# Down projections of 34 expert passes in three products of split operands, with the rows' low parts made on GpSimd

**Profiler page.** The page is one execution under the profiler, slowest core; times in us unless marked ns, Lnnn a source line. Parts: engine busy times, 40 slices in busy tenths (PEclk is TensorE's granted clock), DMA queues, the critical chain, the costliest instruction groups (busy, mean ns, idle before and its releaser), DMA issues.

```text
span 3043.5 us, 44659 instructions
## 1 busy us (share of the span) xinstructions
PE 2780.9 (91%) x16824; PEld 2352.3 (77%) x16824; DVE 1930.9 (63%) x4541; ACT 1310.9 (43%) x2160; POOL 182.7 (6%) x234
## 2 busy tenths in 40 slices
PE   5999999878887999999998788979999999999999
PEld 4788899656665888788886566658887878889998
DVE  5555444578676688878454686775988884543443
ACT  3456455454232434343443442234343434455554
POOL 1000000110022000000101110130000000000000
PEclk9899999899897999999999898989999999999999
DMA  2000112000010111101110000002010110011111
GB/s 89 28 29 29 42 42 85 4 1 1 25 34 20 70 35 42 35 28 49 35 41 1 15 1 19 29 18 77 28 35 28 42 49 22 17 60 50 42 49 42
DMA packets 33807, 105.87 MB, mean 35 GB/s; under 512 B 4220, under 2 KB 8931, under 8 KB 33213
## 3 DMA queue, kind: packets, MB, share of 16 engines
q1 hardware_dynamic: 33597, 103.02, 10.3%
HBM read 100.91 MB, written 2.10 MB: 34 GB/s over the span
## 4 chain that ended last, share of the span: by engine, by line
PE 69%; DVE 23%; issue 4%; ACT 3%; POOL 1%; SPq 0%; DMA 0%; DVEq 0%; ACTq 0%; POOLq 0%
PE wide L1108 12%; PE wide L1109 12%; PE wide L1110 11%; PE wide L1523 10%; PE bank L1123 5%; PE bank L1108 4%; PE bank L1110 3%; PE bank L1109 3%; DVE tiny L2190 2%; PE wide L1420 2%; DVE P L2434 2%; DVE MASK L2435 2%; DVE MASK L2441 1%; DVE P L2443 1%; PE bank L1608 1%
## 5 line engine op out<-in xcount | busy, mean ns | idle before, releaser
L1843 ACT ACTIVATE H_raw<-wide,cols 128x512 f32<-128x512 f32 x544 | 373.6, 688 | 860.0 <-PE wide L1110 859.2
L1523 PE MATMUL wide<-W_raw,H_raw 128*128 128x256 f32 x2176 | 520.9, 383 | 21.8 <-DVE X L2305 21.8
L1108 PE MATMUL wide<-XT_hi,W_hi 128*128 128x512 f32 x1088 | 477.0, 438 | 4.5 <-ACT H_raw L1843 2.2
L1523 PEld LDWEIGHTS wide<-W_raw,H_raw 128*128 128x128 f32 x2176 | 411.9, 191 | 87.0 <-issue 25.2
L1109 PE MATMUL wide<-XT_lo,W_hi 128*128 128x512 f32 x1088 | 430.8, 396 | 0.0
L1110 PE MATMUL wide<-XT_hi,W_lo 128*128 128x512 f32 x1088 | 429.0, 394 | 0.0
L2298 DVE TENSOR_TENSOR H_lo<-H_raw,H_hi 128x512 fp32r<-128x512 f32 x272 | 188.4, 693 | 242.6 <-ACT H_hi L1846 240.9
L1108 PE MATMUL wide<-W_hi,H_hi 128*128 128x256 f32 x1088 | 312.3, 287 | 2.9 <-DVE X L2305 2.9
L1109 PE MATMUL wide<-W_lo,H_hi 128*128 128x256 f32 x1088 | 311.7, 287 | 0.0
L1110 PE MATMUL wide<-W_hi,H_lo 128*128 128x256 f32 x1088 | 311.7, 287 | 0.0
L1110 PEld LDWEIGHTS wide<-XT_hi,W_lo 128*128 128x128 f32 x1088 | 206.5, 190 | 47.8
(11 more groups left out here) (294 smaller groups left out, 4988.3 us busy)
## 6 DMA issues: line engine op xcount, KB each, us to landing
W_raw<-in_blocks SPq DMA_DIRECT2D x136, 512.0 KB, 3.5
V_raw<-in_blocks SPq DMA_DIRECT2D x37, 512.0 KB, 3.6
X<-in_x SPq DMA_DIRECT2D x4, 512.0 KB, 6.7
V_whole<-in_up_embed SPq DMA_DIRECT2D x2, 1024.0 KB, 4.8
out<-X SPq DMA_DIRECT2D x4, 512.0 KB, 4.0
P<-in_ctxw SPq DMA_DIRECT2D x5, 256.0 KB, 5.5
rows<-in_rows SPq DMA_DIRECT2D x1, 1024.0 KB, 5.1
P<-in_ctxw SPq DMA_DIRECT2D x5, 128.0 KB, 7.0
```

What stands on the lines that cost most here:

```text
L1108: e.matmul(out, lh, rh, start=first, stop=False, skip_group_check=True)
L1523: m = e.matmul(out, raw[:, i * P:(i + 1) * P], j.wd[f // 4].hold.it[2][:, f % 4 * D:(f % 4 + 1) * D], start=f == 0 and i % 2 == 0, stop=f ...
L1843: e.activation(raw[:, :], j.ups[p].it[:, :], ACT.Gelu, bias=bias).then_inc(j.gelu[p][0], 1)
```

**Starting point.**

| what | value |
|---|---|
| time, median of 3 runs | 3036.5 us (3034.3 to 3040.74) |
| profiled execution, its own time | 3045.7 us |
| its span | 3043.5 us, mean granted clock 0.955 |
| busy PE / DVE / ACT / POOL | 2780.9 / 1930.9 / 1310.9 / 182.7 us |
| chain that ended last | PE 69%, DVE 23%, issue 4%, ACT 3%, POOL 1% |
| H_lo on DVE, 128x512 (L2298) | x272, mean 693 ns |
| W_lo on DVE, 128x1024 (L2040) | x102, mean 1224 ns |
| H_hi on ACT, 128x512 (L1846) | x272, mean 632 ns |
| W_hi on ACT, 128x1024 (L1670) | mean 1049 ns in 1064 to 1400 us |
| adds of two SBUF tiles on POOL, 128x256 | x96 in four lines, means 742 to 848 ns |
| DVE in 1064 to 1400 us: the largest lines with both inputs in SBUF | 178 us of the 336 us |
| plain down projection (L1523) in 1064 to 1400 us | x682 records, eight to an H row |

**Reference program.**

```python
def _L3_ffn_ref(x, W1, b1, W2, b2, Wr, br):
    ...                                    # weights: softmax over the top 2 of 8 logits
    h = jax.nn.gelu(jnp.einsum('td,edh->eth', xf, W1) + b1[:, None, :], approximate=False)
    expert_out = jnp.einsum('eth,ehd->etd', h, W2) + b2[:, None, :]
    out = jnp.einsum('etd,te->td', expert_out, weights)
...
def _L2_ffn_ref(hidden_states, Wg, bg, Wu, bu, Wd, bd, Wq, keys, down_embed, up_embed):
    ...
    sim = jnp.einsum('btphn,hkpn->pbthk', q, keys)
    sc, ix = jax.lax.top_k(sim, KPH)
    ...                                    # 8 x 8 sums, the best 8 of them, a gather of 1024 small experts
    experts_states = jnp.einsum('bthk,bthkd->btd', w, ue)
    mlp = jax.nn.silu(hidden_states @ Wg + bg) * (hidden_states @ Wu + bu) @ Wd + bd
    return mlp + experts_states
```

**Patch.** The jobs of the two plain groups are no longer plain but `aside`. Their down weights are now split as those of the other groups are (hi by ScalarE, lo by VectorE, once for the two chunks), ScalarE also writes the high part of each H row, and the down projection is three matmuls of split operands in place of one plain one. The low part of these H rows, a 128x512 subtraction of two SBUF tiles, is made by POOL; in the other two groups it stays with VectorE. The order of the jobs and the buffers are the same.

```diff
     def expert(layer, b, e, at, pace=1.0):
...
-        plain = (layer, b) in ((0, 1), (3, 0))
+        aside = (layer, b) in ((0, 1), (3, 0))
...
-            job = Job("weight", 3, name=name, big=True, plain=plain and name[2] == "d")
+            job = Job("weight", 3, name=name, big=True)
...
-            job = Job("expert", 24, layer=layer, b=b, item=e, c=c, final=e == n - 1, plain=plain)
+            job = Job("expert", 24, layer=layer, b=b, item=e, c=c, final=e == n - 1, aside=aside)
...
                 if not j.plain:
-                    j.lo.append(raised("h_lo"))
+                    j.lo.append(raised("h_lo_aside" if j.aside else "h_lo"))
...
                 elif kind == "expert":
-                    if p in range(8, 16) and not j.plain:
+                    if p in range(8, 16) and not j.plain and not j.aside:
                         hh, hl, raw = j.hs[p - 8].it[0:3]
                         e.wait_ge(*j.hi[p - 8])
                         e.tensor_tensor(hl[:, :], raw[:, :], hh[:, :].bitcast(F32), ALU.subtract).then_inc(j.lo[p - 8][0], 1)
...
         def gpsimd(e):
...
+                elif kind == "expert":
+                    if p in range(8, 16) and j.aside:
+                        hh, hl, raw = j.hs[p - 8].it[0:3]
+                        e.wait_ge(*j.hi[p - 8])
+                        e.tensor_tensor(hl[:, :], raw[:, :], hh[:, :].bitcast(F32), ALU.subtract).then_inc(j.lo[p - 8][0], 1)
```

More of the change, by code:

```diff
@@ L86, in __init__ @@
     def __init__(self, kind, phases, tile=0, c=0, b=0, layer=0, key=0, item=0, h=0, name="", gain=None, second=False,
-                 big=False, whole=False, final=False, plain=False):
+                 big=False, whole=False, final=False, plain=False, aside=False):
         self.kind, self.phases, self.tile, self.c, self.b, self.layer, self.key = kind, phases, tile, c, b, layer, key
         self.item, self.h, self.name, self.gain, self.second = item, h, name, gain, second
-        self.big, self.whole, self.final, self.plain = big, whole, final, plain
+        self.big, self.whole, self.final, self.plain, self.aside = big, whole, final, plain, aside
 class Signals:
```

**Outcome.** Slower: a run takes 5.2% more time than it did.

| | before | changed |
|---|---|---|
| time, median | 3036.6 us (4 runs, 3034.3 to 3040.7) | 3195.6 us (4 runs, 3192.0 to 3199.8) |
| ratio | | 1.0522, 95% interval 1.0504 to 1.0541 |
| profiled span | 3043.5 us | 3195.6 us |
| PE busy / not busy | 2780.9 / 262.6 us | 2754.5 / 441.1 us |
| DVE busy | 1930.9 us | 2123.1 us |

The account below looks back on a forecast made before the run. PE set the pace before; VectorE was to become the limit in the product keys. 3036.5 + 47 for VectorE's excess - 20 saved outside these stretches + 10 of waits gave about 3073 us, range 2985 to 3125 us.

Parts of the forecast that it names:

- VectorE gets 34 W_lo splits (the low parts of the down weights) and 0.7 us per subtraction of POOL: In a 152 us product-key window, VectorE's 129 us grows by 6 us of W_lo and 27 us of contention to 162 us.
- VectorE becomes the limit and costs the part by which its work exceeds the window, 47 us, plus 10 us of waits: In the product keys, VectorE exceeds the 152 us window by 6% of some 775 us, +47 us; PE's waits add 10 us.
- The split form saves PE 79 us, of which 20 us outside the product keys are kept: Down projections: PE saves 0.29 us for each of 272 H rows, 79 us; the 70 rows outside product keys save 20 us.
- If POOL's subtractions cost VectorE only 0.3 us each, the time is 2985 us: Strongest other side, product keys: VectorE needs about 147 us per window, most of PE's saving stays, time about 2985 us.

**Why the prediction missed: the direction and the contention were right, the size was a quarter.**

**The main cause of the outcome.** POOL's 272 subtractions of SBUF tiles, put beside VectorE's product keys, hold VectorE up, and PE waits for VectorE. With the subtractions left out (the third matmul takes the high part again) the changed kernel took 3058.3 us, with them 3195.6: 137 of the 159 us. Of these, 111 us are time in which PE has no work and 26 us are PE's matmuls taking longer. With one such instruction of POOL for each H row put into the kernel before, its result used by nobody, that kernel lost 84 us. VectorE is busy 2123.1 us with them and 1969.6 us without, at the same instructions: 153.5 us, 0.56 us for each of POOL's. The groups of the changed kernel show which operations lose (busy, mean ns):

```profile
L2435 DVE TENSOR_TENSOR MASK<-CX,RY 128x1024 f32<-128x1024 f32 x64 | 100.7, 1574 | 0.0
...
L1911 DVE TENSOR_SCALAR P<-X,mv,rs 128x256 f32<-128x256 f32 x112 | 52.4, 531 | 8.1 <-POOL rs L2465 7.9
...
L2402 DVE TENSOR_REDUCE RY<-ONES 128x128 f32<-128x1024 f32 x32 | 39.0, 1220 | 1.1
```

Before the change these three had means of 1218, 454 and 1220 ns. The one with two SBUF inputs and the tensor_scalar from SBUF grew; the reduction of one input did not, and neither did the update of X from PSUM (477 ns both times). An operation of two SBUF inputs is lengthened when it starts while POOL's subtraction is running, from 1.22 to as much as 2.33 us; where VectorE's had started first, it kept its 1.22 us and POOL's took longer, 1.97 us in place of 1.30.

The Trainium skill, GPSIMD Engine Reference, section "8. Key points", says that GpSimd shares its SBUF interfaces with VectorE, with "contention with DVE instructions in a 2-port perf mode or with two SBUF inputs". The trace agrees for the operations of two SBUF inputs, with 2.30 us where it is 1.22 us alone; for the tensor_scalar no row shows in which mode it ran.

**VectorE gets 34 W_lo splits (the low parts of the down weights) and 0.7 us per subtraction of POOL: right in kind, a little high in size.** The forecast rested on one meeting in the trace of before, 1.23 us for a subtraction of 0.69 us. For a VectorE operation that meets POOL it said 1.1 us; the trace after shows up to 1.13 us, 0.86 us on average. Only 180 operations were lengthened by POOL's 272 subtractions, so per subtraction it was 0.56 us, not 0.7. POOL's subtraction was put at 1.5 us alone and 2.2 us contended; it took 1.30 us (median) and 1.47 us on average. W_lo cost 39 us of busy time, as 34 x 1.22 = 42 said. In all VectorE rose by 192 us, where these terms add up to about 232 us.

**VectorE becomes the limit and costs the part by which its work exceeds the window, 47 us, plus 10 us of waits: this is the step that failed.** It treated VectorE's idle 23 us in each window of 152 as room to be filled before anything is lost, so that of 33 us of new work per window only 10 us would show. (10 of 152 us over 775 us is 51 us, not 47; that slip doesn't matter.) The runs show no such room. In steps, each with its time: split form with no low parts 3026.3 us; with VectorE's W_lo 3058.3 us, 32 us for 39 us of VectorE; with POOL's subtraction over half the columns 3106.6 us, 48 us for 59 us of VectorE; with all of it 3195.6 us, 137 us for 153.5 us. That is 0.8 to 0.9 us of time for each microsecond on VectorE, from the smallest amount on. In the kernel before, 112 us of VectorE cost 84 us, 0.75, though PE had been busy 145 to 147 us of 152 us in the product keys. With VectorE making these low parts itself, 166 us more on VectorE cost 108 us, 0.65.

The trace gives the order of VectorE's work as the reason, though no run moved the update of X to another place in it. VectorE takes its work in sequence, and the update of X, which adds an expert's result to X and so frees PE's accumulators, stands behind a run of product-key operations of 1.2 us, or 2.3 us with POOL beside it. PE's waits for this update rose from 25 us to 105 us, the longest to 13.1 us, and those for W_lo from 2 to 43 us, where the forecast had 10 us for all waits. VectorE, too, never filled a window: 140.1 us of 152 is the most the changed kernel has in the windows read.

**The split form saves PE 79 us, of which 20 us outside the product keys are kept: the saving on PE was there, the gain almost wasn't.** With the split form and no low parts made for it at all, PE's busy time fell by 66 us, and the kernel by 14 us; at least 40 us returned as time in which PE had no work. With POOL at work PE's busy time fell by only 26 us. One part of that is seen: where PE had stood idle, it came back at half speed. After a wait of 8.17 us (PE timeline of the changed kernel):

```profile
1222.77 0.55 PE L1108 MATMUL wide<-W_hi,H_hi 128*128 128x256 f32 x1 [8.17 <-DVE X L2305]
1223.12 0.42 PE L1109 MATMUL wide<-W_lo,H_hi 128*128 128x256 f32 x1
1223.34 0.41 PE L1110 MATMUL wide<-W_hi,H_lo 128*128 128x256 f32 x1
...
1230.11 0.28 PE L1109 MATMUL wide<-W_lo,H_hi 128*128 128x256 f32 x1
1230.23 0.28 PE L1110 MATMUL wide<-W_hi,H_lo 128*128 128x256 f32 x1
```

The starts are 0.21 us apart after the wait and 0.12 us apart a few microseconds later. The granted clock of a whole window there fell from 0.99 or 1.00 to 0.90, between PE's levels of 1.2 and 2.4 GHz. So waits were paid for twice, and the sum had no term for it: with POOL's subtractions PE was busy 26 us longer than without them, with the same matmuls.

**If POOL's subtractions cost VectorE only 0.3 us each, the time is 2985 us: not so either.** With half the columns in each of POOL's subtractions they cost VectorE (2028.6 - 1969.6) / 272 = 0.22 us each, and the kernel took 3106.6 us. Even with the subtractions left out it took 3058.3 us. That way out had the same fault: it counted VectorE's load against the window and not against the order.

**What stays open.** VectorE making the low parts itself gave 3166.4 us, 29 us less than with POOL at nearly the same VectorE busy time (2135.4 against 2123.1 us). PE's waits for W_lo are 8.1 us there and 42.6 us with POOL. That the meetings with POOL fall in the long runs ahead of the X updates and the W_lo splits is a possible reason that was not tried by itself. Nor was it tried what an earlier place of the X update in VectorE's order would give back.

**What to carry to other kernels.**

A second engine at 85% busy, whose in-order results free the buffers of an engine at 97%, is no slack to be filled: here each microsecond added to it cost 0.65 to 0.9 us. Before work goes to an idle engine, look for a moment in the trace where the two already meet; here one pair of rows gave a price per meeting of 1.1 us, and up to 1.13 us was measured. The cheapest experiment is the new work put into the old kernel with nobody using it: here it alone shows 84 us of loss, and it needs nothing of the rest of the change. And a saving on the engine that looks like the limit is worth what remains when its waits for the next one are counted again: 14 us of 79 us here.

**What the runs showed of the hardware that was not expected.**

A 128x512 subtraction of SBUF tiles on POOL, 1.30 us long, lengthened a VectorE operation of two SBUF inputs that started just after it by 1.1 us, and a 128x256 one of 0.74 us did so by 0.54 us. It was not a sharing of speed but a wait for the one that had started first: a VectorE operation already under way kept its 1.22 us, and POOL's subtraction took 1.97 us. In such moments the two engines together got little more done than one of them: a subtraction and a VectorE operation of 1.30 and 1.22 us alone, started 0.06 us apart, took 2.39 us together. The update of X, with an input in PSUM, was not lengthened in any of the 50 times that it overlapped one of POOL's subtractions (at most 484 ns). POOL results that nobody read cost 2.8% of the kernel.
